# GIN layers by gathered edges: each half's products follow its sums, and padding tiles at each layer's end are not gathered

### Which function is being tuned?

```python
def _gin_agg(h, src, dst, eps, n_nodes):
    agg = jax.ops.segment_sum(h[src], dst, num_segments=n_nodes)
    return (1.0 + eps) * h + agg
...
h = _gin_agg(x, src, dst, eps1, n)            # 12500 x 256
h = jax.nn.relu(h @ W1a + b1a)                # 256 -> 512
h = jax.nn.relu(h @ W1b + b1b)                # 512 -> 512
h = _gin_agg(h, src, dst, eps2, n)            # 12500 x 512
h = jax.nn.relu(h @ W2a + b2a)                # 512 -> 512
out = h @ W2b + b2b                           # 512 -> 256
...
x = _layernorm(x + out, axis=-1)              # all float32
```

### What was edited?

On TensorE the transposes of a half follow its sums at once. In the first layer the order is then: product with W1a, first third of the next window's float32 sums, product with W1b, second third, last product, last third, the other window. In the second: first third, last product, the rest. ScalarE's and VectorE's steps are reordered to match. The last round of each layer is written out apart from the loop: its last window has 9 tiles instead of 14 (what lies behind is padding), the sums and the high and low parts of the other tiles are left out, and no tile of that round is fetched row by row. GpSimd thus issues 51 gathers in the last round instead of 55. The ring of rows is laid out flat, still two windows deep, and ScalarE fetches its 48 rows in chunks of 8, 16, 8 and 16 instead of three of 16. The core of the diff:

```diff
-RING = 2 * TILES
+RING_W = [2, 2]
+LAST_TILES = -(-(N_EDGES - (N_WIN - 1) * SPACING) // P)
-ACT_CHUNKS = (16, 16, 16)
+ACT_CHUNKS = (8, 16, 8, 16)
...
+        def gathered(kind, j, t):
+            if kind == LAST and j == WINS - 1:
+                return t < LAST_TILES
+            return not (kind == STEADY and j == FETCH_J and t == FETCH_T)
...
 # SyncE
-                def round_steps(r, last=False):
+                def round_steps(r, next_fetch=False, last=False):
                     round_loads(r, layer, False, (2, 3))
-                    sp.wait_ge(fetch_at_ready, r - layer)
-                    sp.nop(nofuse=True)
-                    fetch_chunk(0)
+                    if not last:
+                        sp.wait_ge(fetch_at_ready, fetches_to(r, layer))
+                        sp.nop(nofuse=True)
+                        fetch_chunk(0)
                     sp.wait_ge(z_done, r * WINS)
                     sp.nop(nofuse=True)
                     own_load(r, layer)
                     store_windows(r - 1, (0,), layer)
-                    fetch_chunk(1)
-                    store_windows(r - 1, (1,), layer)
                     if layer:
...
 # GpSimd
+            def gather_window(layer, w, j, r, kind):
 
                 pool.wait_ge(src_loaded[j], 16 * r + 16)
                 for g, (t0, t1) in enumerate(GROUPS[layer]):
 
+                    tiles = [t for t in range(t0, t1) if gathered(kind, j, t)]
+                    if not tiles:
+                        continue
                     if g < SPLIT[layer]:
-                        pool.wait_ge(low_done, pieces_before(w, layer) - 2 * PER_WIN[layer] + pieces_to(layer, g)
-                                     + LOW_CREDIT)
+                        pool.wait_ge(low_done, pieces_before(w - RING_W[layer], layer) + pieces_to(layer, g) + LOW_CREDIT)
                     else:
-                        pool.wait_ge(groups_summed, w * NG + g - SPLIT[layer] + 1)
+                        pool.wait_ge(groups_summed, groups_after(w - RING_W[layer]) - NG + g - SPLIT[layer] + 1)
                     pool.nop(nofuse=True)
-                    for t in range(t0, t1):
-                        slot = (j % 2) * TILES + t
-                        if fetched_tile and j == FETCH_J and t == FETCH_T:
-                            continue
-                        pool.indirect_dma_start(out=rows[:, slot, 0:F_TAB[layer]], out_offset=None, in_=table[layer][0:N_NODES, :],
+                    for t in tiles:
+                        pool.indirect_dma_start(out=rows_at(layer, j, t, t + 1), out_offset=None, in_=table[layer][0:N_NODES, :],
                                                 in_offset=bass.IndirectOffsetOnAxis(ap=src_idx[:, j, t:t + 1], axis=0)
-                                                ).then_inc(rows_landed[slot], 16)
...
 # TensorE
+                PARTS = range(NG - SPLIT[layer])
+                def sum_part(n, j, r, kind, bank_waits=True, shared=True):
+                    w = r * WINS + j
                     into = sum_ps[:, j % 2, 0:F]
+                    if n == 0:
+                        pe.wait_ge(onehot_built, (w + 1) * (1 + TILES))
+                        if bank_waits:
+                            pe.wait_ge(z_done, w - 1)
+                        if shared:
+                            for k, tile in enumerate((high, low)):
+                                mm = nc.tensor.matmul(into, onehot[:, j % 2, 0, :],
+                                                      part(tile, layer, j + 1, TILES - 1, TILES), start=(k == 0), stop=False)
+                            mm.then_inc(shared_used, 1)
+                    cut_short = kind == LAST and j == WINS - 1
+                    for t in range(*GROUPS[layer][SPLIT[layer] + n]):
+                        if cut_short and t >= LAST_TILES:
+                            continue
+                        if gathered(kind, j, t):
+                            pe.wait_ge(rows_landed[slot_of(layer, j, t)], gathers_to(layer, r, kind, j, t))
+                            tile = rows_at(layer, j, t, t + 1)
+                        else:
+                            for landed in fetch_landed:
+                                pe.wait_ge(landed, 16 * ROWS_SEM * fetches_to(r, layer))
+                            tile = fetched[:, 0:F]
+                        mm = nc.tensor.matmul(into, onehot[:, j % 2, 1 + t, :].bitcast(F32), tile,
+                                              start=(t == 0 and not shared), stop=(cut_short and t == LAST_TILES - 1))
+                    if cut_short and n == PARTS[-1]:
+                        mm.then_inc(groups_summed, 1 + SPLIT[layer])
+                        return
+                    mm.then_inc(groups_summed, 1)
+                    if n < PARTS[-1]:
+                        return
...
-                first_h = layer * 2 * ROUNDS
-                for j in range(WINS):
-                    if j == 2 and layer == 0:
-                        transpose_half(first_h, 0)
-                    if j == 3:
-                        if layer == 0:
-                            pe.wait_ge(weights_in, 16 * 8)
-                            first_products(first_h)
-                        else:
-                            transpose_half(first_h, 0)
-                    sum_window(r0 * WINS + j, j, r0, bank_waits=(layer == 1 or j >= 2), shared=(j > 0), fetched_tile=False)
-                last_product(first_h, reused=layer == 1)
-                with pe.Fori(r0 + 1, r0 + ROUNDS) as r:
-                    for h, j0 in ((2 * r - 1, 2), (2 * r, 0)):
-                        j = 2 - j0
-                        if layer == 0:
-                            transpose_half(h, j0)
-                            sum_window(r * WINS + j, j, r)
-                            first_products(h)
-                        else:
-                            sum_window(r * WINS + j, j, r)
-                            transpose_half(h, j0)
-                        sum_window(r * WINS + j + 1, j + 1, r)
-                        last_product(h)
-                h = 2 * (r0 + ROUNDS) - 1
+                def half_and_windows(h, j0, r, kind, reused=True):
+                    a, b = 2 - j0, 3 - j0
+                    transpose_half(h, j0)
+                    if layer == 0:
+                        first_product(h)
+                        sum_part(0, a, r, kind)
+                        second_product(h)
+                        sum_part(1, a, r, kind)
+                        last_product(h, reused)
+                    else:
+                        sum_part(0, a, r, kind)
+                        last_product(h, reused)
+                        sum_part(1, a, r, kind)
+                    sum_part(2, a, r, kind)
+                    sum_window(b, r, kind)
+                first, last = r0, r0 + ROUNDS - 1
+                for j in range(HALF):
+                    sum_window(j, first, FIRST, bank_waits=(layer == 1), shared=(j > 0))
+                if layer == 0:
+                    pe.wait_ge(weights_in, 16 * 8)
+                half_and_windows(2 * first, 0, first, FIRST, reused=(layer == 1))
+                with pe.Fori(first + 1, last) as r:
+                    half_and_windows(2 * r - 1, 2, r, STEADY)
+                    half_and_windows(2 * r, 0, r, STEADY)
+                half_and_windows(2 * last - 1, 2, last, LAST)
+                half_and_windows(2 * last, 0, last, LAST)
+                h = 2 * last + 1
                 transpose_half(h, 2)
                 if layer == 0:
-                    first_products(h)
+                    first_product(h)
+                    second_product(h)
                 last_product(h)
 
...
 # ScalarE
+                def half_steps(h, j0, r, kind, stores_before):
+                    a, b = 2 - j0, 3 - j0
+                    fetching = kind == STEADY
...
 # VectorE
+                def rounds_sums(r, kind):
+                    sums(r, 0, kind, result=(2 * r - 1, 2, r - 1, resid_batches(r)))
+                    sums(r, 1, kind)
+                    sums(r, 2, kind, result=(2 * r, 0, r, resid_batches(r)))
+                    sums(r, 3, kind)
+                first, last = r0, r0 + ROUNDS - 1
                 for j in range(WINS):
-                    sums(r0, j, reused=layer == 1)
-                if layer:
-                    result_half(2 * r0, 0, r0, resid_batches(r0))
-                with dve.Fori(r0 + 1, r0 + ROUNDS) as r:
-                    dve.wait_ge(fetch_idx_in, 16 * (r - layer))
+                    sums(first, j, FIRST, reused=(layer == 1),
+                         result=(2 * first, 0, first, resid_batches(first)) if j == HALF else None)
+                with dve.Fori(first + 1, last) as r:
+                    dve.wait_ge(fetch_idx_in, 16 * fetches_to(r, layer))
                     nc.vector.tensor_scalar(fetch_at[:, :], fetch_idx[:, :], float(F * 4), None, ALU.mult
                                             ).then_inc(fetch_at_ready, 1)
```

(135 more changed lines are left out.)

75 lines of the change are left out of this document (17 added, 58 removed).

### What does the profiler show before the change?

The page is one execution under the profiler, slowest core; times in us unless marked ns, Lnnn a source line. Parts: engine busy times, 40 slices in busy tenths (PEclk is TensorE's granted clock), DMA queues, the critical chain, the costliest instruction groups (busy, mean ns, idle before and its releaser), DMA issues.

```text
span 3962.1 us, 61299 instructions
## 1 busy us (share of the span) xinstructions
PE 3570.5 (90%) x12100; PEld 2191.0 (55%) x12100; DVE 1265.1 (32%) x4747; ACT 827.3 (21%) x1682; POOL 2939.0 (74%) x3091
## 2 busy tenths in 40 slices
PE   5889899998999999998979999999998999999998
PEld 4666676666766666666634444444444444444444
DVE  3222222222222222222223333334333333434333
ACT  1222222222222222222211222222122222212221
POOL 6777777777777777777567777777777777777774
PEclk9999999999999999999999999999999999999998
DMA  4444444444444444444368787787878788787875
GB/s 144 134 129 134 129 131 128 125 134 128 133 129 131 129 127 132 128 133 129 98 206 253 238 248 242 241 248 235 253 237 250 240 244 245 235 252 237 252 238 173
DMA packets 360835, 728.06 MB, mean 184 GB/s; under 512 B 132072, under 2 KB 179214, under 8 KB 360808
## 3 DMA queue, kind: packets, MB, share of 16 engines
q0 software_dynamic: 197248, 606.14, 51.7%
q1 hardware_dynamic: 154646, 114.50, 9.5%
q10 hardware_dynamic: 8914, 7.15, 0.6%
HBM read 683.46 MB, written 44.04 MB: 184 GB/s over the span
## 4 chain that ended last, share of the span: by engine, by line
PE 36%; POOL 29%; issue 13%; ACTq 9%; DMA 6%; ACT 3%; DVE 2%; POOLq 0%; SPq 0%; DVEq 0%
POOL rows L478 29%; PE sum_ps L583 14%; PE a_ps L615 10%; PE b_ps L638 9%; ACTq L304 7%; DMA rows<-hidden,src_idx 4%; DMA rows<-in_x,src_idx 2%; PE sum_ps L591 2%; ACTq L294 1%; PE b_ps L636 1%; DVE onehot L854 1%; ACT aT L719 1%; PE sum_ps L568 1%; ACT a_ps L701 0%; ACT t_ps L701 0%
## 5 line engine op out<-in xcount | busy, mean ns | idle before, releaser
L583 PE MATMUL sum_ps<-rows,onehot 128*128 128x256 f32 (+1 forms) x5268 | 1897.3, 508 | 214.1 <-DMA rows<-hidden,src_idx 114.4
L478 POOL DMA_INDIRECT rows<-hidden,src_idx x1541 | 1469.0, 953 | 508.0 <-issue 490.0
L478 POOL DMA_INDIRECT rows<-in_x,src_idx x1541 | 1468.6, 953 | 480.1 <-issue 449.0
L583 PEld LDWEIGHTS sum_ps<-rows,onehot 128*128 128x128 f32 x5268 | 984.9, 195 | 1027.7 <-issue 449.4
L854 DVE TENSOR_SCALAR onehot<-iota,dst_rel 128x128 fp32r<-128x128 f32 x3375 | 697.4, 299 | 8.0
L940 DVE TENSOR_TENSOR low<-rows,t_ps 128x512 fp32r<-128x512 f32 x112 | 77.0, 687 | 1309.6 <-ACT t_ps L701 1309.6
L615 PE MATMUL a_ps<-aT,w1b_s 128*128 128x256 f32 x1792 | 406.0, 385 | 31.6 <-ACT aT L719 31.6
L638 PE MATMUL b_ps<-w2a_s,hT 128*128 128x512 f32 x896 | 393.7, 592 | 0.6 <-ACT hT L719 0.6
L615 PEld LDWEIGHTS a_ps<-aT,w1b_s 128*128 128x128 f32 x1792 | 338.9, 192 | 99.6 <-ACT aT L719 55.0
L940 DVE TENSOR_TENSOR low<-rows,a_ps 128x512 fp32r<-128x512 f32 x224 | 153.8, 687 | 545.0 <-ACT a_ps L701 544.7
L698 ACT ACTIVATE high<-rows 128x512 fp32r<-128x512 f32 x336 | 208.5, 621 | 556.2 <-issue 504.6
(11 more groups left out here) (72 smaller groups left out, 1585.1 us busy)
## 6 DMA issues: line engine op xcount, KB each, us to landing
fetched<-in_x SPq DMA_DIRECT2D x2160, 1.0 KB
fetched<-hidden SPq DMA_DIRECT2D x2160, 2.0 KB
hidden<-staged SPq DMA_DIRECT2D x112, 256.0 KB, 3.3
own<-hidden SPq DMA_DIRECT2D x112, 256.0 KB
rows<-in_x,src_idx POOLq DMA_INDIRECT x1541, 2.8
rows<-hidden,src_idx POOLq DMA_INDIRECT x1541, 4.5
fetched<-in_x ACTq DMA_DIRECT2D x1296, 1.0 KB
fetched<-hidden ACTq DMA_DIRECT2D x1296, 2.0 KB
```

The costliest lines, as they stand in the source:

```text
L478: pool.indirect_dma_start(out=rows[:, slot, 0:F_TAB[layer]], out_offset=None, in_=table[layer][0:N_NODES, :], in_offset=bass.IndirectOffse ...
L583: mm = nc.tensor.matmul(into, onehot[:, j % 2, 1 + t, :].bitcast(F32), rows[:, slot, 0:F], start=(t == groups[n_split][0] and not shared), ...
```

### How long did it take before?

| | |
|---|---|
| time, median of 3 | 3963.0 us |
| profiled execution: its own time, span | 3963.84 us, 3962.1 us |
| granted TensorE clock, mean | 0.963 |
| TensorE busy | 3570.5 us (90%) |
| GpSimd busy | 2939.0 us (74%) |
| VectorE, ScalarE busy | 1265.1 us (32%), 827.3 us (21%) |
| HBM read and written | 683.46 MB, 44.04 MB |
| DMA engines busy, slices of layer 1 and 2 | about 4 tenths, 7 to 8 tenths |

### Did it help?

Change in run time: -0.83%.

The changed kernel takes 3934.63 us, the median of 4 runs (3930.38 to 3938.21), against 3966.64 us for the kernel before, the median of 4 runs (3962.74 to 3973.57). The ratio is 0.9917, with a 95% interval of 0.9898 to 0.9936: faster by 32.0 us by the medians, where 21 us was forecast. The forecast started from 3963.0 us; that time multiplied by the ratio is 3930 us. The profiled execution took 3933.66 us, its span is 3931.9 us, and its mean granted clock is 0.987 instead of 0.963.

A forecast was written before the change was run, and what follows sets the result against it. The prediction took GpSimd's stream of 3082 row gathers, one every 1.25 us, to bound the kernel. Its terms summed to 3963 - 11 (between the layers) - 10 (at the end) = 3942 us, with a range of 3934 to 3955.

The forecast's parts named there:

- The gathers bound the steady rounds: Steady rounds: GpSimd's gathers, one every 1.25 us, set the pace, so reordering TensorE's work inside a round should bring nothing.
- Between the layers 11 us less: Between the layers: the second layer's gathers were to start about 11 us earlier.
- 7.0 us product: First layer's end: an older half's last product, 7.0 us between last sums and transposes, was to move inside the sums.
- 2.8 us of padding sums: First layer's end: some 2.8 us of TensorE's sums were to be left out.
- 1 to 2 us of handshakes: First layer's end: 1 to 2 us of handshakes were to be covered.
- At the end 10 us less: End of the second layer: product, wait and padding sums saved, less newly exposed work, were to give 10 us.
- about 4 us of padding sums: End of the second layer: about 4 us of padding sums were to go.
- a product of 5.0 us: End of the second layer: an older half's last product, about 5.0 us, was to go from behind the last sums.
- about 3 us of a wait: End of the second layer: the 3.14 us in which the transposes wait for ScalarE was mostly to go.
- 2 us newly exposed: End of the second layer: 2 us of newly exposed z and transposes were to count against the savings.
- The strongest rival: Second layer's steady rounds: exposed z and ScalarE's copies add 51 us, about 3993 us; slower had chance 0.08.

### Why was the prediction right and wrong?

**The gathers bound the steady rounds, so their reordering brings nothing there: right in what was traced.** GpSimd started 1463 gathers in a stretch of 1840 us of the second layer before and 1464 after. The gathers up to each layer's last half took 3817.6 us before and 3819.0 us after, and in the second layer none started more than 1.44 us behind the one before it. Only one execution of the kernel before was traced, though, and seven more, timed beside the experiments, took 3952.22 to 3985.35 us; where the slowest of them lost its time is not known.

**The main cause of the gain** is what follows the streams of gathers: from the first gather of a layer's last half to the second layer's first gather, and to the end. These stretches shrank from 140.0 to 108.4 us, by 31.6 us; the streams themselves took 1.4 us more, and the spans of these two executions differ by 30.2 us (32.0 us by the medians). Of the 31.6 us, 11.9 us lie between the layers and 19.7 us at the end.

**Between the layers 11 us less: the number right, one term too small.** The prediction added up a 7.0 us product moved into the sums, 2.8 us of padding sums and 1 to 2 us of handshakes. Measured from the last half's first gather to the second layer's first gather: 72.2 us before and 60.3 us after, 11.9 us less; in the three other executions with both changes in this layer it was 13.5 to 14.4 us less. One piece is certain: from the last sum to the next layer's first gather it took 31.3 us in both kernels with the old order and 25.1 us in all six executions with the new one. That is the product less the z that it used to cover, 6.2 us, and the order alone does it. The rest, up to the last sum, was 5.7 us in the first execution and 7.3 to 8.2 us in the others, where the prediction had 3.8 to 4.8 us. That 11 us was met so closely is partly luck.

**At the end 10 us less: wrong, it was 19.7 us.** This is the step that failed, and two of its terms were mis-sized. The first is "about 4 us of padding sums". From the last half's first gather to the last sum, the second layer took 40.7 us before, 32.9 us with the padding alone left out and 32.4 us with both changes, so the padding was worth 7.8 to 8.2 us. The prediction counted the sums that TensorE spares and held that the four gathers (5 us) count only as far as TensorE's chain shrinks. But the chain trailed the gathers by under 1 us (the last sum came 8.1 us behind the last gather, 7.2 and 7.3 us with the order alone, where TensorE waited for rows), and with the padding left out it was the last gather that ended the sums. That gather came 27.6 us after the half's first instead of 32.6 us, and the last sum ended 4.8 us after it instead of 8.1 us: 4.9 us from the gathers left out and 3.3 us from a shorter window behind the last one. With the new order in both kernels the same comparison gives 7.2 to 7.9 us, 40.0 and 40.4 us with the padding and 32.4 to 32.8 us without. TensorE could follow: it ended the window before the last half 8.4 us behind that half's first gather before, and 4.5 us behind with the padding alone left out. Whether it was earlier there because the last round has no row-by-row fetches, or because the granted clock had not fallen as it did in the kernel before (0.67 and 0.76 around that gather), was not told apart.

The second term is the end itself, from the last sum on: 27.2 us before, 15.6 us in the profiled execution after, 11.5 us less where the sum had about 6 (a product of 5.0 us, about 3 us of a wait, less 2 us newly exposed). Of these the moved product gives 4.0 us (putting it back alone, without the wait, made the end 19.7 us). The wait of the transposes for ScalarE gives 2.8 us (3.14 us before, 0.35 us after), and the remaining 4.7 us is the clock of the last product: two windows of 3.78 us at a granted clock of 0.50 against 2.0 us at 1.00. The prediction took every product at the full clock. This last part is luck and not earned by the change: in a second execution the changed kernel had the low clock and took 20.2 us, and the new order alone had it in both windows once and in one of them once. At the same low clock the two stretches of the second layer's end gave some 15 us less than before, still more than 10, and the gain outside the streams was 28.4 us, still more than 21.

**The two changes together.** Outside the streams of gathers the order alone gains 14.2 and 19.0 us in two executions, the padding alone 8.8 us, and the two together 31.6 and 28.4 us. In the second layer they simply add up: up to the last sum the padding gives 7.8 us alone and 7.2 to 7.9 us on top of the order. In the first layer the same stretch shrank by 0.9 us with the padding alone, by 0.2 and 2.6 us with the order alone, and by 5.7 to 8.2 us with both. The last sum waits for the later of the last gather and TensorE's chain. With only the order changed TensorE arrives in time, sums a full window and waits for rows in it. With only the padding left out TensorE was 11.6 us behind the gathers when the last half began, so that four gathers less changed little; as this is one execution, whether the old order always lags so there is not shown.

**The way to a slower time did not come about.** The strongest rival held that transposes right behind the sums would cost TensorE 3 us a half, more than it had to spare, and add 51 us. The wait for z is real, 79.8 us in 112 halves or 0.7 us each, with 38.5 us for the copy of the transposes. But the same order takes away 59.4 us before the product with W1b, 39.8 us for the split parts and 14.6 us for the one-hot matrices. In these waits and those of the transposes for ScalarE (22.2 us before, 19.4 us after) TensorE spent 136.0 us before and 137.7 us after.

### What carries over to other kernels?

Where one engine's stream sets the pace, an ordering of the others is worth only what it takes off the path at the stream's stops: list what stands between the last item and the next start, and move all of it that is older work in front of the last items. Items left out of the stream's end are worth their time in the stream (here 5 us for four gathers) and what stands behind the last one, but only where the chain is not the later: 7.8 us in the second layer, 0.9 us in the first, where the chain lagged. And when the whole time scatters by more than the effect (here the same 3028 gathers took 3812 to 3830 us in eight executions), cut the trace at fixed instructions and compare the pieces: with the new order the piece from the first layer's last sum to the next gather took 25.10 to 25.12 us in six executions.

### What did the runs show of the hardware?

The new order went with more clock. With the old order the second layer's steady rounds had a mean granted clock of 0.97 in both kernels that have it, with the new order 1.00 in all six executions; TensorE's end of window 1 lay 7.0 us behind the next gather on average before and 4.7 us after. What of the order raised the clock was not tried. It brought no time here, since the gathers set the pace.

The clock at the very end changes between executions of one program: 0.50, which is the 1.2 GHz level, or 1.00, the 2.4 GHz level, for the same last product behind the same two waits of 0.84 and 0.35 us. The Trainium skill's page "TensorE: Matmul & The Clock Gate" says, in the section "Part 1: The HAM clock gate (the "warmup" mystery)", that the activity is watched in a window which runs freely and does not start anew with the kernel, so that the point of a change moves from run to run. The two executions agree with that; they don't show the window.

A gather of 128 rows takes GpSimd 951 to 958 ns on average whether the rows have 1 KB or 2 KB, and the stream keeps its 1.25 us step while the DMA engines are busy 0.45 or 0.80 of the time. The step belongs to the execution: its median was 1.251 us in three of the eight and 1.254 us in five, the same in both layers of each. Of the two executions of the changed kernel one had the one and one the other, and so with the order alone. Over 3028 gathers that makes some 9 us of the streams' scatter of 17.6 us.
